# All five queues of a two-layer graph kernel in another order, with the same instructions

## The chip, the cores and the metric

The kernel runs on one core of a Trainium2 chip. The metric is the device time of one execution in microseconds, the median of several runs. Five engines work side by side, each through its own queue in order, and wait for each other by semaphores: TensorE (PE, with its weight loads PEld), VectorE (DVE), ScalarE (ACT), GpSimd (POOL) and SyncE (SP), which issues the DMA transfers.

## What is computed

64 graphs of 256 nodes with 256 features go through two layers. The first is a graph attention layer (applied twice, then normalization, a feed-forward block with ReLU and another normalization), the second a relational attention with 8 heads and four relations, and a feed-forward block with GELU. Cut to what matters:

```python
# layer 0, for h = x, then for the result again
Wh = h @ W
e = leaky_relu(Wh @ a[:F] + swapaxes(Wh @ a[F:], 1, 2))
h = softmax(where(adj > 0, e, NEG), axis=1) @ Wh
# ... then
h = layernorm(x + h)
x = layernorm(h + relu(h @ w_ff1 + b_ff1) @ w_ff2 + b_ff2)
# layer 1
attn = softmax(q @ k.T / sqrt(32))                    # 8 heads
out = sum(attn * (adj == r) @ v_r for r in range(4))
x = layernorm(x + out @ Wo + bo)
x = layernorm(x + gelu(x @ W1 + b1) @ W2 + b2)
```

## The kernel before

Each graph is 256 x 256, two tiles of 128 rows. Matrix products in the projections, the feed-forward blocks and the graph attention are made from three products of split numbers (high by high, high by low, low by high; L305 to L307), so every such operand has a `_hi` half from ScalarE and a `_lo` half from VectorE or GpSimd.

The work on a graph is cut into stages, and one body of the loop does a different stage of each of several graphs. In body t the graph a = t + 1 is in the first layer's feed-forward block (`ff0`), b = t in the second layer's attention (`att1`), c = t + 2 in the graph attention (`gat`), d = t - 1 in the second feed-forward block (`ff1`), e = t + 3 at its start (`nxt`), f = t - 2 at its last normalization (`old`). The bodies run from t = -3 to 65; those from t = 2 to 61 have the parts of ff0, att1, gat, ff1 and old, and t = 3 to 60 are a loop on the device. Each engine has its own body function, `pe_body`, `act_body`, `dve_body`, `pool_body` and `sp_body`, which writes out by hand the order of its steps. Nothing else sets the order: an engine takes its steps one after another, and each waits for the semaphores at its head.

Steps that matter here:

- `pe_up(g, l, m)` makes a quarter of the first feed-forward product, `pe_down(g, l, i, half)` a part of the second. They share the PSUM bank ps_f with the second half of V (`pe_v(b, 1)`) and with two residual sums. So `pe_up(d, 1, 2)` waits until VectorE's `dve_v(b, 1)` has read V out of ps_f (v_set), and `pe_up(c, 0, 0)` until VectorE's `dve_norm` has added what `pe_down(d, 1, 1, 1)` left there (ysum, L865).
- `pe_scores`, `pe_least_turn` and `pe_scores_turned` make the attention scores, take them again transposed and subtract their row's least value; `pe_av_all` and `pe_av_one` multiply attention and masked attention with V. `pe_turn` transposes a normalized graph, `pe_gat_rows`, `pe_gat_cols` and `pe_gat_mix` belong to the graph attention.
- `act_norm_end` scales and shifts a normalization, `act_turned` copies a transposed graph, `act_prob` and `act_sum` are exponentials, `act_hidden` is the ReLU or GELU, `act_gat_exp` the exponential of the graph attention, `act_ao` copies the reciprocal sums.
- `dve_norm(g, n)` adds a residual (L865) and makes the statistics (L869 to L877). `dve_gat_score` is three passes: leaky ReLU (L826), then for either half the sum with the mask and the least value (L833). `dve_v` adds the bias to V (L905), `dve_rec` is a reciprocal (L951), `dve_mask` makes masked attention (L954), `dve_flag` reads into a register whether other edge values than 0 and 1 occur; `dve_mask_more` and `dve_v_more` do work in that case alone, which these inputs don't have. `dve_gat_in` (L807) and `dve_fence` (L811) prepare a loaded graph.
- `pool_rstd(g, n)` is a power and a product (L1097, L1100), `pool_affine(g, n)` a product with the gain and a sum with the shift (L1112, L1115), `pool_hidden` the low half of the feed-forward's middle (L1120), `pool_gat_in` that of a loaded graph (L1093), `pool_rec_wide` a small copy (L1130).

Of the kernel before, what the change touches and what calls it, by code (L numbers as in the profile page):

```python
# [16 lines left out]
def adj_seq_kernel(nc: bass.Bass, x, xT, adjT, p0, p1, vectors, columns, out):  # L17
# [39 lines left out]
    with ctx:  # L57
# [228 lines left out]
        def sp_body(sp, t, nxt, gat, ff0, att1, ff1, old):  # L286

            a, b, c, d, e, f = t + 1, t, t + 2, t - 1, t + 3, t - 2
            if att1:
                sp_edges1(sp, b)  # L290
                sp_reach(sp, b)
            if gat:
                sp_nodes(sp, c)
            if nxt:
                sp_features(sp, e)
                sp_edges0(sp, e)
            if old:
                sp_store(sp, f)


            pass
# [277 lines left out]
        def pe_body(pe, t, nxt, gat, ff0, att1, ff1, old):  # L579
# [17 lines left out]
            if gat:  # L597
                pe_gat_wh1(pe, c, 1)
                if isinstance(t, int) and t == -1:
                    pe_qk_setup(pe)  # L600
            if att1:
                pe_least_turn(pe, b, 1)
            if ff0:
                pe_down(pe, a, 0, 0, 1)
                pe_down(pe, a, 0, 1, 0)
            if ff1:
                pe_turn(pe, d, 2)
            if ff0:
                pe_down(pe, a, 0, 1, 1)
            if att1:  # L610
                pe_scores_turned(pe, b, 1)
                pe_v(pe, b, 0)
                pe_flag(pe, b)
            if ff1:
                pe_up(pe, d, 1, 0)
            if att1:
                pe_v(pe, b, 1)
                pe_v_more(pe, b)
            if ff0:
                pe_turn(pe, a, 1)  # L620
                if isinstance(t, int) and t == -1:
# [16 lines left out]
            if ff1:  # L638
# [101 lines left out]
        def act_body(act, t, nxt, gat, ff0, att1, ff1, old):  # L740

            a, b, c, d, e, f = t + 1, t, t + 2, t - 1, t + 3, t - 2
            if ff0:
                act_hidden(act, a, 0, 0)
            if gat:
                act_gat_exp(act, c, 0)
            if att1:
                act_prob(act, b, 0, 0)
                act_prob(act, b, 0, 1)
            if ff0:  # L750
                act_hidden(act, a, 0, 1)
                act_hidden(act, a, 0, 2)
                act_hidden(act, a, 0, 3)
            if att1:
                act_sum(act, b, 1, 0)
            if ff1:
                act_norm_end(act, d, 2)
            if att1:
                act_sum(act, b, 1, 1)
            if ff1:  # L760
                act_turned(act, d, 2)
            if gat:
                act_gat_pre(act, c, 1)
            if att1:
                act_prob(act, b, 1, 0)
                act_prob(act, b, 1, 1)
            if ff0:
                act_norm_end(act, a, 1)
            if old:
                act_norm_end(act, f, 3)  # L770
            if gat:
                act_gat_wh(act, c, 1)
            if ff0:
                act_turned(act, a, 1)
            if gat:
                act_gat_exp(act, c, 1)
                if isinstance(t, int) and t == -2:
                    act_qkv_setup(act)
                    act_up_setup(act, 1)
                    act_down_setup(act, 1)  # L780
            if ff1:
                act_hidden(act, d, 1, 0)
            if att1:
                act_ao(act, b, 0)
            if ff1:
                act_hidden(act, d, 1, 1)
                act_hidden(act, d, 1, 2)
                act_hidden(act, d, 1, 3)
            if ff0:
                act_qk(act, a)  # L790
            if gat:
# [206 lines left out]
        def dve_body(dve, t, nxt, gat, ff0, att1, ff1, old):  # L998

            a, b, c, d, e, f = t + 1, t, t + 2, t - 1, t + 3, t - 2  # L1000
            if ff0:
                dve_turned(dve, a, 0)
                if isinstance(t, int) and t == -1:
                    dve_rows_setup(dve)
            if gat:
                dve_gat_wh12(dve, c, 0)
            if att1:
                dve_least(dve, b, 0, 1)
                dve_rec(dve, b, 0, 0)
            if ff1:  # L1010
                dve_ao(dve, d, 1)
            if att1:
                dve_least_parts(dve, b, 0)
            if old:
                dve_norm(dve, f, 3)
            if att1:
# [1 line left out]
            if gat:  # L1018
                dve_gat_score(dve, c, 0)
                if isinstance(t, int) and t == -2:  # L1020
                    dve_bias_setup(dve, 0)
            if ff1:
                dve_norm(dve, d, 2)
            if gat:
# [3 lines left out]
                    dve_qkv_lo_setup(dve)  # L1028
            if att1:
                dve_least(dve, b, 1, 0)  # L1030
                dve_least(dve, b, 1, 1)
                dve_least_parts(dve, b, 1)
            if gat:
                dve_gat_wh12(dve, c, 1)
                if isinstance(t, int) and t == -2:
                    dve_qkv_setup(dve)
            if att1:
                dve_least_rows(dve, b, 1)
                dve_adj_top(dve, b)
                dve_mask(dve, b, 0)  # L1040
            if ff1:
                dve_turned(dve, d, 2)
            if att1:
                dve_rec(dve, b, 0, 1)
                dve_rec(dve, b, 1, 0)
                dve_reach(dve, b)
            if ff0:
                dve_norm(dve, a, 1)
            if att1:
                dve_flag(dve, b)  # L1050
                dve_v(dve, b, 0)
            if gat:
                dve_gat_score(dve, c, 1)
            if att1:
                dve_rec(dve, b, 1, 1)
                dve_v(dve, b, 1)
                dve_v_more(dve, b)
            if gat:
                dve_gat_wh(dve, c, 1)
            if att1:  # L1060
                dve_mask_more(dve, b, 0)
# [4 lines left out]
            if nxt:  # L1066
                dve_gat_in(dve, e)
                if isinstance(t, int) and t == -3:
                    dve_both_setup(dve)
                    dve_up_setup(dve, 0)  # L1070
            if gat:
                dve_gat_split(dve, c, 1)
# [4 lines left out]
            if att1:  # L1077
                dve_ao(dve, b, 0)
                dve_mask(dve, b, 1)
                dve_mask_more(dve, b, 1)  # L1080
            if gat:
                dve_norm(dve, c, 0)
            if ff0:
                dve_qk_lo(dve, a)
            if nxt:
                dve_fence(dve, e)
            if ff0:
                dve_least(dve, a, 0, 0)


        def pool_gat_in(pool, g):
# [41 lines left out]
        def pool_body(pool, t, nxt, gat, ff0, att1, ff1, old):  # L1133

            a, b, c, d, e, f = t + 1, t, t + 2, t - 1, t + 3, t - 2
            if ff1:
                pool_rstd(pool, d, 2)
            if ff0:
                pool_hidden(pool, a, 0, 1)
                pool_hidden(pool, a, 0, 2)  # L1140
# [2 lines left out]
                pool_rstd(pool, f, 3)  # L1143
            if ff0:
                pool_rstd(pool, a, 1)
            if att1:
                pool_rec_wide(pool, b, 0)
                pool_rec_wide(pool, b, 1)
            if old:
                pool_affine(pool, f, 3)  # L1150
            if ff1:
                pool_hidden(pool, d, 1, 0)
                pool_hidden(pool, d, 1, 1)
            if nxt:
                pool_gat_in(pool, e)
                if isinstance(t, int) and t == -3:
                    pool_down_setup(pool, 0)
            if gat:
                pool_rstd(pool, c, 0)
            if ff1:  # L1160
# [9 lines left out]
                pool_hidden(pool, c, 0, 0)  # L1170
            if ff0:
                pool_affine(pool, a, 1)


        def rows(w):
# [284 lines left out]
```

## Time and profile before

| | us |
|---|---|
| median of 3 runs | 3078.45 |
| lowest and highest run | 3074.08, 3078.82 |
| profiled execution, its own time | 3077.95 |
| its span, first to last instruction | 3076.2 |
| TensorE busy in the span | 2961.3 |
| ScalarE, VectorE, GpSimd busy | 2435.4, 2364.7, 1822.1 |

The busy times are shares of one execution. An iteration of the loop is read from TensorE's timeline: the first matmul of `pe_scores_turned(b, 0)` (L514 after L575) begins a body.

### The profile page before, as it was taken

How to read it: one execution, taken by the hardware profiler on the slowest of the kernel's cores; microseconds unless marked ns; L12 is line 12 of the kernel's file. 1: busy time of each engine (PE TensorE's matmuls, PEld its weight loads, DVE VectorE, ACT ScalarE, POOL GpSimd, SP SyncE). 2: the span in 40 equal slices, each digit the busy share in tenths (PEclk: the TensorE clock that was granted, in tenths of full speed). 3: DMA queues.
4: the chain of work that ended last, by engine and by line, in shares of the span. 5: the costliest groups of instructions: out<-in, count | busy, mean ns of one | idle time of the engine just before them, and what ended most of it. 6: DMA issues, size and time to landing. Idle time of an engine off the chain costs nothing.

```text
span 3076.2 us, 85870 instructions
## 1 busy us (share of the span) xinstructions
PE 2961.3 (96%) x30308; PEld 2675.5 (87%) x30308; DVE 2364.7 (77%) x5615; ACT 2435.4 (79%) x5962; POOL 1822.1 (59%) x1749
## 2 busy tenths in 40 slices
PE   5799999999999999999999999999999999999996
PEld 5698898898888888888888888888888888888885
DVE  5677787787787787787787787787787787787763
ACT  3588888888888888888888888888888888888874
POOL 3256666666666666666666656656656656656654
PEclk7899999999999999999999999999999999999998
DMA  3000010000010000100100110100110100110100
GB/s 142 22 29 26 31 31 24 31 31 23 32 31 23 32 31 22 32 31 21 33 31 21 33 31 21 34 31 21 34 31 21 34 31 20 34 31 20 34 15 15
DMA packets 101954, 93.68 MB, mean 30 GB/s; under 512 B 14736, under 2 KB 101008, under 8 KB 101776
## 3 DMA queue, kind: packets, MB, share of 16 engines
q1 hardware_dynamic: 101904, 93.00, 9.6%
q8 instruction: 33, 0.54, 0.1%
q14 instruction: 17, 0.14, 0.0%
HBM read 76.17 MB, written 16.78 MB: 30 GB/s over the span
## 4 chain that ended last, share of the span: by engine, by line
PE 94%; DVE 4%; ACT 1%; issue 1%; DVEq 0%; POOL 0%; DMA 0%; POOLq 0%; ACTq 0%; SPq 0%
PE ps_f L305 12%; PE ps_f L307 11%; PE ps_f L306 11%; PE ps_ao L528 8%; PE ps L305 5%; PE ps L306 5%; PE ps L307 5%; PE ps_ao L305 4%; PE ps L494 4%; PE ps L514 4%; PE ps_ao L575 4%; PE ps_g L305 3%; PE ps_g L306 3%; PE ps_g L307 3%; PE ps_ao L306 3%; PE ps_ao L307 3%
## 5 line engine op out<-in xcount | busy, mean ns | idle before, releaser
L1120 POOL TENSOR_TENSOR hid_lo<-hid_full,hid_hi 128x512 fp32r<-128x512 f32 x512 | 681.9, 1341 | 601.3 <-ACT hid_hi L700 600.6
L305 PE MATMUL ps_f<-down_w_hi,hid_hi 128*128 128x256 f32 x2048 | 589.2, 288 | 1.6 <-ACT hid_full L696 1.1
L306 PE MATMUL ps_f<-down_w_lo,hid_hi 128*128 128x256 f32 x2048 | 572.1, 279 | 0.0
L307 PE MATMUL ps_f<-down_w_hi,hid_lo 128*128 128x256 f32 x2048 | 571.8, 279 | 0.0
L714 ACT ACTIVATE ps<-ps,s_least 128x256 f32<-128x256 f32 x1024 | 457.5, 449 | 14.3 <-DVE s_least L932 7.1
L1097 POOL TENSOR_TENSOR rstd<-vareps,neg_half 128x2 f32<-128x2 f32 x256 | 181.4, 708 | 471.6 <-DVE vareps L876 471.6
L307 PEld LDWEIGHTS ps_f<-down_w_hi,hid_lo 128*128 128x128 f32 x2048 | 389.7, 190 | 0.0
L305 PEld LDWEIGHTS ps_f<-down_w_hi,hid_hi 128*128 128x128 f32 x2048 | 386.5, 189 | 2.8 <-ACT hid_full L696 1.2
L306 PEld LDWEIGHTS ps_f<-down_w_lo,hid_hi 128*128 128x128 f32 x2048 | 386.7, 189 | 0.0
L932 DVE TENSOR_REDUCE s_least<-ps 128x4 f32<-128x1024 f32 x256 | 307.3, 1222 | 94.4 <-PE ps L494 94.4
L954 DVE SCALAR_TENSOR_TENSOR masked<-adj_in,prob 128x1024 f32<-128x1024 int32 x256 | 372.3, 1496 | 9.0 <-issue 8.6
L737 ACT ACTIVATE norm<-norm,centre,rstd 128x256 f32<-128x256 f32 x512 | 273.7, 595 | 87.7 <-POOL centre L1100 87.4
L700 ACT ACTIVATE hid_hi<-hid_full 128x512 fp32r<-128x512 f32 x512 | 323.6, 632 | 16.2
L725 ACT ACTIVATE prob<-ps 128x1024 f32<-128x1024 f32 x256 | 248.5, 1024 | 98.2 <-PE ps L518 97.9
L305 PE MATMUL ps_f<-hT_hi,up_w_hi 128*128 128x256 f32 x768 | 219.3, 286 | 39.9 <-DVE norm L865 39.9
L305 PE MATMUL ps<-hT_hi,up_w_hi 128*128 128x256 f32 x768 | 227.0, 296 | 1.5 <-DVE hT_lo L881 1.5
L307 PE MATMUL ps_f<-hT_hi,up_w_lo 128*128 128x256 f32 x768 | 214.5, 279 | 0.0
L306 PE MATMUL ps_f<-hT_lo,up_w_hi 128*128 128x256 f32 x768 | 214.4, 279 | 0.0
L306 PE MATMUL ps<-hT_lo,up_w_hi 128*128 128x256 f32 x768 | 214.3, 279 | 0.0
L307 PE MATMUL ps<-hT_hi,up_w_lo 128*128 128x256 f32 x768 | 214.1, 279 | 0.0
L714 ACT ACTIVATION_READ_ACCUMULATOR ps<-ps,s_least 128x1 f32 x1024 | 213.5, 209 | 0.0
L696 ACT ACTIVATE hid_full<-ps_f,col_vectors 128x256 f32<-128x256 f32 x384 | 158.6, 464 | 62.4 <-PE ps_f L307 62.4
(171 smaller groups left out, 9490.3 us busy)
## 6 DMA issues: line engine op xcount, KB each, us to landing
adj_in<-adj_keys SPq DMA_DIRECT2D x128, 256.0 KB, 2.6
xT_in<-x_features SPq DMA_DIRECT2D x64, 256.0 KB, 2.8
norm<-x_nodes SPq DMA_DIRECT2D x64, 256.0 KB, 2.7
out_nodes<-norm SPq DMA_DIRECT2D x64, 256.0 KB, 2.1
row_vectors<-all_row_vectors SPq DMA_DIRECT2D x1, 1536.0 KB, 11.1
raw_up<-L_w_ff SPq DMA_DIRECT2D x1, 1024.0 KB, 7.9
raw_down<-L_w_ff SPq DMA_DIRECT2D x1, 1024.0 KB, 10.0
raw_v<-L_Wv SPq DMA_DIRECT2D x4, 256.0 KB, 9.7
```

Source lines behind the costliest of these rows:

```text
L305: nc.tensor.matmul(ps_out, left[0], right[0], start=first, stop=False)
L306: nc.tensor.matmul(ps_out, left[0], right[1], start=False, stop=False)
L307: return nc.tensor.matmul(ps_out, left[1], right[0], start=False, stop=last)
L528: done = nc.tensor.matmul(ps_ao[h * DH:(h + 1) * DH, 0, hg * N:(hg + 1) * N], v_sb[:, j, col:col + DH], weights(h, j), start=(first and j ...
L700: act.activation(hid[0][:, 2 * m:2 * m + 2, :], hid_full[:, 2 * m:2 * m + 2, :], ACT.Copy).then_inc(hid_hi[l].sem, 1)
L714: act.activation(ps1[:, h, i * N:(i + 1) * N], ps1[:, h, i * N:(i + 1) * N], ACT.Exp, bias=s_least[:, col:col + 1], scale=-1.0, accum_out= ...
L725: act.activation(prob[hg][:, 2 * m:2 * m + 2, :, :].rearrange("p h c n -> p h (c n)"), ps1[:, 2 * m:2 * m + 2, :], ACT.Exp, scale=-1.0).th ...
L737: act.activation(norm[n][:, i, :], norm[n][:, i, :], ACT.Identity, bias=centre[n][:, i:i + 1], scale=rstd[n][:, i:i + 1]).then_inc(norm_se ...
L932: dve.tensor_reduce(s_least[:, cols], ps1[:, 2 * m:2 * m + 2, :].rearrange("p b (c n) -> p (b c) n", n=N), AX.X, ALU.min).then_inc(s_least ...
L954: return nc.vector.scalar_tensor_tensor(out=masked[:, 2 * m:2 * m + 2, :], in0=edges.unsqueeze(1).broadcast_to([P, 2, C * N]), scalar=scal ...
L1097: pool.tensor_tensor(rstd[n][:], vareps[n][:], neg_half[:], ALU.pow).then_inc(rstd_set[n].sem, 1)
L1120: pool.tensor_tensor(hid[1][:, 2 * m:2 * m + 2, :], hid_full[:, 2 * m:2 * m + 2, :], value(hid[0][:, 2 * m:2 * m + 2, :]), ALU.subtract).t ...
```

## The change

No instruction is added, removed or altered. The five body functions call the same steps in another order. Some calls cross the edge of a body and then have another letter: `dve_qk_lo`, the first `dve_least` and `dve_fence` move from a body's end to the next one's start or middle (a becomes b, e becomes c), `dve_mask_more(b, 1)` likewise, and `pool_rstd(d, 2)` goes from a body's start to the end of the one before, which is the same place in GpSimd's sequence. SyncE's second load of the adjacency is issued one body earlier. What follows is the diff of the body functions, cut where only a setup of the first bodies stands.

```diff
         def sp_body(sp, t, nxt, gat, ff0, att1, ff1, old):
-            if att1:
-                sp_edges1(sp, b)
-                sp_reach(sp, b)
-            if gat:
-                sp_nodes(sp, c)
             if nxt:
                 sp_features(sp, e)
+            if gat:
+                sp_nodes(sp, c)
+            if att1:
+                sp_reach(sp, b)
+            if ff0:
+                sp_edges1(sp, a)
+            if nxt:
                 sp_edges0(sp, e)
@@ pe_body
-            if att1:
-                pe_least_turn(pe, b, 1)
+            if ff1:
+                pe_turn(pe, d, 2)
             if ff0:
                 pe_down(pe, a, 0, 0, 1)
                 pe_down(pe, a, 0, 1, 0)
-            if ff1:
-                pe_turn(pe, d, 2)
+            if att1:
+                pe_least_turn(pe, b, 1)
             if ff0:
                 pe_down(pe, a, 0, 1, 1)
             if att1:
+                pe_v(pe, b, 0)
                 pe_scores_turned(pe, b, 1)
-                pe_v(pe, b, 0)
                 pe_flag(pe, b)
-            if ff1:
-                pe_up(pe, d, 1, 0)
-            if att1:
                 pe_v(pe, b, 1)
                 pe_v_more(pe, b)
+            if ff1:
+                pe_up(pe, d, 1, 0)
@@
-            if ff1:
-                pe_up(pe, d, 1, 3)
             if gat:
                 pe_gat_mix(pe, c, 1)
+            if ff1:
+                pe_up(pe, d, 1, 3)
@@
+            if nxt:
+                pe_gat_rows(pe, e)
             if ff1:
                 pe_down(pe, d, 1, 0, 1)
             if nxt:
-                pe_gat_rows(pe, e)
                 pe_gat_cols(pe, e)
@@ act_body
+            if ff1:
+                act_norm_end(act, d, 2)
+                act_turned(act, d, 2)
             if att1:
                 act_sum(act, b, 1, 0)
-            if ff1:
-                act_norm_end(act, d, 2)
+            if gat:
+                act_gat_pre(act, c, 1)
             if att1:
                 act_sum(act, b, 1, 1)
-            if ff1:
-                act_turned(act, d, 2)
-            if gat:
-                act_gat_pre(act, c, 1)
-            if att1:
-                act_prob(act, b, 1, 0)
-                act_prob(act, b, 1, 1)
-            if ff0:
-                act_norm_end(act, a, 1)
             if old:
                 act_norm_end(act, f, 3)
             if gat:
                 act_gat_wh(act, c, 1)
-            if ff0:
+            if att1:
+                act_prob(act, b, 1, 0)
+            if ff0:
+                act_norm_end(act, a, 1)
                 act_turned(act, a, 1)
             if gat:
                 act_gat_exp(act, c, 1)
+            if att1:
+                act_prob(act, b, 1, 1)
             if ff1:
                 act_hidden(act, d, 1, 0)
-            if att1:
-                act_ao(act, b, 0)
-            if ff1:
                 act_hidden(act, d, 1, 1)
                 act_hidden(act, d, 1, 2)
+            if att1:
+                act_ao(act, b, 0)
+            if ff0:
+                act_qk(act, a)
+            if ff1:
                 act_hidden(act, d, 1, 3)
-            if ff0:
-                act_qk(act, a)
             if gat:
                 act_norm_end(act, c, 0)
+            if att1:
+                act_ao(act, b, 1)
+            if gat:
                 act_turned(act, c, 0)
             if ff0:
                 act_sum(act, a, 0, 0)
-            if att1:
-                act_ao(act, b, 1)
-            if ff0:
                 act_sum(act, a, 0, 1)
@@ pool_body
-            if ff1:
-                pool_rstd(pool, d, 2)
@@
             if ff0:
                 pool_rstd(pool, a, 1)
+            if old:
+                pool_affine(pool, f, 3)
             if att1:
                 pool_rec_wide(pool, b, 0)
                 pool_rec_wide(pool, b, 1)
-            if old:
-                pool_affine(pool, f, 3)
-            if ff1:
-                pool_hidden(pool, d, 1, 0)
-                pool_hidden(pool, d, 1, 1)
             if nxt:
                 pool_gat_in(pool, e)
+            if ff1:
+                pool_hidden(pool, d, 1, 0)
+                pool_hidden(pool, d, 1, 1)
@@
             if ff0:
                 pool_affine(pool, a, 1)
+            if att1:
+                pool_rstd(pool, b, 2)
```

VectorE's body has most of its lines moved. Its steps in a body with all parts, before:

```
turned(a,0) gat_wh12(c,0) least(b,0,1) rec(b,0,0) ao(d,1) least_parts(b,0) norm(f,3)
least_rows(b,0) gat_score(c,0) norm(d,2) gat_wh(c,0) gat_split(c,0) least(b,1,0)
least(b,1,1) least_parts(b,1) gat_wh12(c,1) least_rows(b,1) adj_top(b) mask(b,0)
turned(d,2) rec(b,0,1) rec(b,1,0) reach(b) norm(a,1) flag(b) v(b,0) gat_score(c,1)
rec(b,1,1) v(b,1) v_more(b) gat_wh(c,1) mask_more(b,0) turned(a,1) gat_in(e)
gat_split(c,1) ao(b,0) mask(b,1) mask_more(b,1) norm(c,0) qk_lo(a) fence(e) least(a,0,0)
```

and after:

```
qk_lo(b) mask_more(d,1) least(b,0,0) turned(a,0) least(b,0,1) gat_wh12(c,0)
least_parts(b,0) ao(d,1) fence(c) norm(f,3) least_rows(b,0) gat_score(c,0) rec(b,0,0)
norm(d,2) gat_wh(c,0) gat_split(c,0) least(b,1,0) rec(b,0,1) least(b,1,1) gat_wh12(c,1)
least_parts(b,1) adj_top(b) turned(d,2) mask(b,0) reach(b) least_rows(b,1) norm(a,1)
v(b,0) rec(b,1,0) flag(b) rec(b,1,1) gat_score(c,1) v(b,1) v_more(b) turned(a,1)
gat_wh(c,1) gat_split(c,1) mask_more(b,0) gat_in(e) mask(b,1) ao(b,0) norm(c,0)
```

## Rows read from the trace of the kernel before

**Rows 1.** The page: engines' busy time and share; the chain that ended last.
```profile
PE 2961.3 (96%) x30308; PEld 2675.5 (87%) x30308; DVE 2364.7 (77%) x5615; ACT 2435.4 (79%) x5962; POOL 1822.1 (59%) x1749
...
PE 94%; DVE 4%; ACT 1%; issue 1%; DVEq 0%; POOL 0%; DMA 0%; POOLq 0%; ACTq 0%; SPq 0%
```

**Rows 2.** Waits of TensorE from 300 to 2900 us: total, times, longest.
```profile
PE ps_f L305 <- DVE norm L865: 37.4, 56, 0.7
```

**Rows 3.** Timeline of TensorE, one iteration: start, length, engine, line, operation, tiles.
```profile
1493.76 0.63 PE L514 MATMUL ps<-qk_parts 32*128 32x256 f32 x12
...
1503.29 0.38 PE L503 MATMUL ps<-ident,least_cols 128*128 128x128 f32 x2
...
1515.37 0.28 PE L305 MATMUL ps_f<-hT_hi,up_w_hi 128*128 128x256 f32 x1
...
1516.62 0.28 PE L307 MATMUL ps_f<-hT_hi,up_w_lo 128*128 128x256 f32 x1
...
1536.62 0.36 PE L305 MATMUL ps_f<-hT_hi,up_w_hi 128*128 128x256 f32 x1 [0.67 <-DVE norm L865]
1536.81 0.28 PE L306 MATMUL ps_f<-hT_lo,up_w_hi 128*128 128x256 f32 x1
...
1537.99 0.28 PE L307 MATMUL ps_f<-hT_hi,up_w_lo 128*128 128x256 f32 x1
...
1539.93 0.62 PE L514 MATMUL ps<-qk_parts 32*128 32x256 f32 x12
```

**Rows 4.** Timeline of VectorE, the same iteration.
```profile
1508.44 0.68 DVE L865 TENSOR_TENSOR norm<-ps_f,res 128x512 f32<-128x512 f32 x1
...
1510.41 0.15 DVE L877 TENSOR_REDUCE below<-meanvar 128x2 f32<-128x2 f32 x1
...
1511.60 0.68 DVE L826 SCALAR_TENSOR_TENSOR score<-score 128x512 f32<-128x512 f32 x1
...
1513.76 0.69 DVE L905 TENSOR_TENSOR v_sb<-ps_f,row_vectors 128x512 f32<-128x512 f32 x1 [0.42 <-PE ps_f L307]
1514.37 0.68 DVE L820 TENSOR_TENSOR wh_lo<-ps_g,wh_hi 128x512 fp32r<-128x512 f32 x1
...
1519.89 3.47 DVE L954 SCALAR_TENSOR_TENSOR masked<-adj_in,prob 128x1024 f32<-128x1024 int32 x2
...
1533.97 0.17 DVE L951 RECIPROCAL s_rec<-s_sum 128x4 f32<-128x4 f32 x1
1534.06 0.39 DVE L995 TENSOR_TENSOR ao<-ps_ao,rec_rows 128x256 f32<-128x256 f32 x1
...
1535.78 0.69 DVE L865 TENSOR_TENSOR norm<-ps_f,norm 128x512 f32<-128x512 f32 x1 [1.04 <-PE ps_f L307]
```

**Rows 5.** Timeline of GpSimd, the same iteration.
```profile
1511.34 0.20 POOL L1100 TENSOR_TENSOR centre<-below,rstd 128x2 f32<-128x2 f32 x1
1511.60 0.94 POOL L1130 COPY rec_wide<-s_rec 128x256 f32<-128x256 f32 x1
...
1513.94 1.29 POOL L1112 TENSOR_TENSOR norm<-norm,row_vectors 128x512 f32<-128x512 f32 x1
1515.32 1.29 POOL L1115 TENSOR_TENSOR norm<-norm,row_vectors 128x512 f32<-128x512 f32 x1
...
1522.23 2.28 POOL L1093 TENSOR_TENSOR gT_lo<-xT_in,gT_hi 128x512 fp32r<-128x512 f32 x1
```

**Rows 6.** Timeline of VectorE in the first bodies, 57 to 62 us.
```profile
59.73 1.51 DVE L833 CUSTOM_DVE_ANT_0 score<-score,adj_in 128x256 f32<-128x256 f32 x1
```

**Rows 7.** Timeline of GpSimd in the first bodies, 57 to 62 us.
```profile
56.52 4.44 POOL L1304 TENSOR_TENSOR down_w_lo<-raw_down,down_w_hi 128x512 fp32r<-128x512 f32 x3
```

**Rows 8.** Waits of TensorE in the first 160 us.
```profile
PE ps L503 <- DVE least_cols L942: 3.9, 2, 2.1
```

**Rows 9.** Timeline of ScalarE, the iteration of rows 3.
```profile
1501.86 0.43 ACT L714 ACTIVATE ps<-ps,s_least 128x256 f32<-128x256 f32 x1
...
1503.66 1.10 ACT L737 ACTIVATE norm<-norm,centre,rstd 128x256 f32<-128x256 f32 x2
```

More of the change, by code:

```diff
@@ L600, in pe_body @@
                     pe_qk_setup(pe)
+            if ff1:
+                pe_turn(pe, d, 2)
+            if ff0:
+                pe_down(pe, a, 0, 0, 1)
+                pe_down(pe, a, 0, 1, 0)
             if att1:
@@ L603, in pe_body @@
             if ff0:
-                pe_down(pe, a, 0, 0, 1)
-                pe_down(pe, a, 0, 1, 0)
-            if ff1:
-                pe_turn(pe, d, 2)
-            if ff0:
                 pe_down(pe, a, 0, 1, 1)
             if att1:
+                pe_v(pe, b, 0)
                 pe_scores_turned(pe, b, 1)
-                pe_v(pe, b, 0)
                 pe_flag(pe, b)
+                pe_v(pe, b, 1)
+                pe_v_more(pe, b)
             if ff1:
                 pe_up(pe, d, 1, 0)
-            if att1:
-                pe_v(pe, b, 1)
-                pe_v_more(pe, b)
             if ff0:
@@ L764, in act_body @@
             if att1:
-                act_prob(act, b, 1, 0)
-                act_prob(act, b, 1, 1)
-            if ff0:
-                act_norm_end(act, a, 1)
+                act_sum(act, b, 1, 1)
             if old:
@@ L780, in act_body @@
                     act_down_setup(act, 1)
+            if att1:
+                act_prob(act, b, 1, 1)
             if ff1:
                 act_hidden(act, d, 1, 0)
+                act_hidden(act, d, 1, 1)
+                act_hidden(act, d, 1, 2)
             if att1:
                 act_ao(act, b, 0)
-            if ff1:
-                act_hidden(act, d, 1, 1)
-                act_hidden(act, d, 1, 2)
-                act_hidden(act, d, 1, 3)
             if ff0:
                 act_qk(act, a)
+            if ff1:
+                act_hidden(act, d, 1, 3)
             if gat:
                 act_norm_end(act, c, 0)
+            if att1:
+                act_ao(act, b, 1)
+            if gat:
                 act_turned(act, c, 0)
@@ L1000, in dve_body @@
             a, b, c, d, e, f = t + 1, t, t + 2, t - 1, t + 3, t - 2
+            if att1:
+                dve_qk_lo(dve, b)
+            if ff1:
+                dve_mask_more(dve, d, 1)
+            if att1:
+                dve_least(dve, b, 0, 0)
             if ff0:
@@ L1004, in dve_body @@
                     dve_rows_setup(dve)
+            if att1:
+                dve_least(dve, b, 0, 1)
             if gat:
@@ L1007, in dve_body @@
             if att1:
-                dve_least(dve, b, 0, 1)
-                dve_rec(dve, b, 0, 0)
+                dve_least_parts(dve, b, 0)
             if ff1:
                 dve_ao(dve, d, 1)
-            if att1:
-                dve_least_parts(dve, b, 0)
+            if gat:
+                dve_fence(dve, c)
             if old:
@@ L1021, in dve_body @@
                     dve_bias_setup(dve, 0)
+            if att1:
+                dve_rec(dve, b, 0, 0)
             if ff1:
@@ L1030, in dve_body @@
                 dve_least(dve, b, 1, 0)
+                dve_rec(dve, b, 0, 1)
                 dve_least(dve, b, 1, 1)
-                dve_least_parts(dve, b, 1)
             if gat:
@@ L1037, in dve_body @@
             if att1:
-                dve_least_rows(dve, b, 1)
+                dve_least_parts(dve, b, 1)
                 dve_adj_top(dve, b)
-                dve_mask(dve, b, 0)
             if ff1:
@@ L1043, in dve_body @@
             if att1:
-                dve_rec(dve, b, 0, 1)
-                dve_rec(dve, b, 1, 0)
+                dve_mask(dve, b, 0)
                 dve_reach(dve, b)
+                dve_least_rows(dve, b, 1)
             if ff0:
@@ L1049, in dve_body @@
             if att1:
+                dve_v(dve, b, 0)
+                dve_rec(dve, b, 1, 0)
                 dve_flag(dve, b)
-                dve_v(dve, b, 0)
+                dve_rec(dve, b, 1, 1)
             if gat:
@@ L1054, in dve_body @@
             if att1:
-                dve_rec(dve, b, 1, 1)
                 dve_v(dve, b, 1)
                 dve_v_more(dve, b)
-            if gat:
-                dve_gat_wh(dve, c, 1)
-            if att1:
-                dve_mask_more(dve, b, 0)
             if ff0:
@@ L1065, in dve_body @@
                     dve_qk_bias_setup(dve)
[L1066 to L1070, printed above, removed]
             if gat:
+                dve_gat_wh(dve, c, 1)
                 dve_gat_split(dve, c, 1)
@@ L1077, in dve_body @@
             if att1:
+                dve_mask_more(dve, b, 0)
+            if nxt:
+                dve_gat_in(dve, e)
+                if isinstance(t, int) and t == -3:
+                    dve_both_setup(dve)
+                    dve_up_setup(dve, 0)
+            if att1:
+                dve_mask(dve, b, 1)
                 dve_ao(dve, b, 0)
-                dve_mask(dve, b, 1)
-                dve_mask_more(dve, b, 1)
             if gat:
                 dve_norm(dve, c, 0)
-            if ff0:
[L1084 to L1088, printed above, removed]
         def pool_gat_in(pool, g):
@@ L1172, in pool_body @@
                 pool_affine(pool, a, 1)
+            if att1:
+                pool_rstd(pool, b, 2)
         def rows(w):
```

3 lines of the change are left out of this document (1 added, 2 removed).

## The prediction

> **What bounds the kernel now.** I read the page first: TensorE is busy 96% of the span and holds 94% of the chain that ended last [rows 1]. So only what makes TensorE wait, or changes the pace of its stream, can move the time. Then its waits in the steady stretch: one wait is left, 0.7 us in each of 56 iterations, for the residual sum on VectorE (L865) [rows 2]. Then TensorE's timeline over one iteration: it starts at 1493.76 and the next at 1539.93, 46.17 us, and every iteration of the loop looks the same [rows 3]. I name times as they stand in this iteration; a time beyond 1539.93 is one of the next, less 46.17. The idle stretch ends at 1536.62: the last products of `pe_down(d, 1, 1, 1)` fill the bank ps_f, VectorE adds from 1535.78 for 0.69 us, and `pe_up(c, 0, 0)`, which writes the same bank, starts 0.15 us after that [rows 3, 4].
>
> **What the change moves.** No instruction is added or removed, so TensorE's own sum stays: 46.17 us with the 0.7 us in it. Sum and order go by the profiled execution: 3077.95 us (span 3076.2); the median of the runs shown, 3078.45, is 0.5 us above it.
>
> *TensorE.* The steps around `pe_up(c, 0, 0)` keep their places, and VectorE reaches that residual sum as early as before, since what is put ahead of it (`dve_fence`, the second `dve_least`) fills time in which it waited for TensorE. The 0.7 us stay. The swaps in the middle exchange steps of the same kinds; everything up to `pe_up(d, 1, 2)` is only permuted, so TensorE still comes to that step at 1515.37 [rows 3]. `pe_turn(d, 2)` comes earlier, at 1503.29 [rows 3], and needs ScalarE's `act_norm_end(d, 2)`: ScalarE is free for it at 1501.86 and takes 1.10 us, so it is done at 1502.96, 0.33 us ahead [rows 9]. It costs nothing as long as those 0.33 us stand, and the difference if they don't. `pe_up(d, 1, 0)` keeps its cover from ScalarE's `act_prob(b, 1, 0)`: one V product still lies between `pe_scores_turned(b, 1)` and it. The other moved waits (the second half of V, `pe_gat_rows`, `pe_qk`, the stores and loads on SyncE) have more, because what they wait for is moved up as well. SyncE's load of the next adjacency now waits for `dve_mask_more` one body later, and the load for `dve_fence` and the store queue behind it; their readers come some microseconds after that, so nothing.
>
> *The step that loses its cover* is the second V sum on VectorE, `dve_v(b, 1)`: `pe_up(d, 1, 2)` waits for it, as both use ps_f. Before, it ran at 1513.76 for 0.69 us, some 0.9 us early [rows 3, 4]. Now three things change at once. VectorE does `dve_gat_score(c, 1)` right ahead of it, with no gap for TensorE in it. GpSimd does `pool_affine(f, 3)` right behind `pool_rstd(a, 1)`, where before it did the small `rec_wide` copy. So the score's three passes, which read two tiles of SBUF, and the two halves of the affine meet.
>
> That the two engines wait for each other is in the trace. The `rec_wide` copy that starts together with the score pass takes 0.94 us at 1511.60; GpSimd's 1522.23 subtract takes 2.28 us where the like 1513.94 and 1515.32 take 1.29 [rows 5]. It ends at 1524.51, 1.15 us after the masked pair (end 1523.36) lets go [rows 4, 5]. The other way round, a score pass at 59.73 took 1.51 us: GpSimd's run ended at 60.96 and the pass 0.28 us later, at 61.24 [rows 6, 7]. There the engines alternated, the one that waits first going next.
>
> The walk: the residual sum of `dve_norm(a, 1)` stays at 1508.44, as the same products release it. Its last reduction starts at 1510.41 [rows 4]; `dve_v(b, 0)` follows at about 1510.5 (its V product is now ahead of `pe_scores_turned(b, 1)`, so it waits no more), 0.61 us to the next start (1513.76 to 1514.37), two reciprocals of 0.09 us (1533.97 to 1534.06): the first score pass runs from 1511.3 for 0.68 us, to 1511.98 [rows 4]. GpSimd's centre product starts at 1511.34 and takes 0.20 us; the affine's product is ready at 1511.5 to 1511.6 [rows 5], after the score pass, so it waits to 1511.98 and ends 1.15 us later, 1513.13. The second score pass ends 0.28 us behind it, 1513.41. The affine's sum is ready 0.09 us after its product (1513.94 and 1.29 to 1515.32 [rows 5]), at 1513.22, ahead of the third pass, so it goes next: 1514.56. The third pass ends at 1514.84. `dve_v(b, 1)` starts just before that, 1514.77, and ends at 1515.46; TensorE goes on 0.15 us later [rows 3, 4], at 1515.61 instead of 1515.37: 0.24 us of waiting. After a wait the first product takes 0.19 us to the next (1536.62 to 1536.81) and not 0.11 (1515.37 to 1516.62 has 11 of 0.114) [rows 3]: 0.08 more. I take 0.30 us an iteration. Behind it, ScalarE's exponentials wait some 0.2 us for the third pass, which the 0.3 us that TensorE is late cover.
>
> The bounds: none, if VectorE keeps the port for the third pass (then `dve_v(b, 1)` ends 1.15 us sooner, 1514.3). At the top GpSimd is first: its product ends at 1512.85, the first pass 0.54 us later (0.68 less 0.14, by which a waiting instruction's 1.29 became 1.15), the affine's sum 1.15 us after that at 1514.54, and two passes and the V sum with the hand-overs bring TensorE to some 1516.1: 0.8 us with the slow restart. I take the walk's value, nearer to the order that rows 4 and 5 give.
>
> The Trainium skill (SBUF — State Buffer, section Who interferes with whom) says that a VectorE instruction with two SBUF inputs contends with a GpSimd instruction that reads SBUF, and the same page of the Trainium skill, section SBUF: two separate sides, that the shared pair is an exclusive lock for the whole instruction, the loser blocked. This speaks against the new place of the affine, and the trace agrees that they exclude each other. Taken to the letter a loser would start from nothing, 0.14 us more at each of four hand-overs (1.29 against 1.15), so 0.86 us an iteration and 3127 us; the rows show the shorter 1.15 [rows 4, 5].
>
> *Pace.* Products of 256 columns run at two paces: 0.114 us each from 1515.37 to 1516.62, and 0.118 from 1536.81 to 1537.99 (10 in 1.18) [rows 3], with no wait shown. The slow pace holds from the first masked attention product to the iteration's end, 108 products by the code. The order of steps may flip it either way: at most 108 x 0.004 = 0.45 us less, and about as much more if 72 fast ones and more turned slow. I take zero, and plus or minus 8 us in all for it.
>
> *Ends.* In the first 160 us TensorE waits 3.9 us in two bodies for `least_cols` [rows 8], behind a `dve_least` that sat after a TensorE wait and is moved ahead of it by some 1.2 us. With the drain I take 3 us off in all (between 0 and 5).
>
> *Sum.* 60 bodies have all parts in question (t = 2 to 61): 60 x 0.30 = 18. 3077.95 + 18 - 3 = 3093 us, 0.5% slower.
>
> **Rivals.** (1) *No wait:* the third score pass goes before the affine's sum, or each step of the walk is 0.2 us shorter. For it: the margin missed is 0.24 us only. Against: the hand-overs of rows 4 to 7. Then 3077.95 - 3 = 3075 us, the other side of my forecast. (2) *GpSimd first:* the load of the flag's register in `dve_flag`, now ahead of the score, holds VectorE back by over 0.2 us. For it: the queue must read a register there. Against: it can be read while the V sum runs. 0.8 x 60 = 48: 3123 us. (3) *Pace:* the slow stretch is set by what precedes it, and `pe_gat_rows` behind the transposes lets the stretch behind it run fast, with no wait at the V sum: half of 108 products, 0.22 x 60 = 13, and the 3 us of the ends: 3062 us. For it: after other transposes the stream is fast. Against: it starts behind the attention product, which stays. (4) That the order doesn't take effect is excluded: each engine's rows stand in the order of its queue.
>
> **How the numbers follow.** Forecast 0.50, rival 1 0.25, rival 2 0.13, rival 3 0.12. About 0.2% (6 us) is what a measurement of this kernel can tell from no change. Slower: 0.50 + 0.13 = 0.63; same: 0.25; faster: 0.12. The range of the forecast alone is 3084 to 3103 (0.2 to 0.4 us an iteration, pace and ends). For 8 in 10 it takes in rival 1 and reaches half way to rival 2: 3068 to 3114, leaving out rival 3 and the rest of rival 2.
>
> **What would show it.** In the changed kernel's waits, a second line in each iteration: TensorE waiting for `v_sb` (L905), some 0.1 to 0.2 us; on VectorE, score passes (L833) of about 1.2 and 1.4 us on the second layer where 0.4 stood; on GpSimd, a long L1112. The line for L865 stays at 0.7. If the passes are 0.4 us, rival 1; if the first pass (L826) is long, rival 2; if TensorE's iteration is shorter with the same waits, rival 3. I am wrong if TensorE waits at `pe_turn(d, 2)` or at `pe_up(d, 1, 0)`, where the covers are thin.

## The result and the profile after

| | before | changed |
|---|---|---|
| median, 20 runs each, us | 3077.51 | 3084.96 |
| lowest and highest | 3071.78, 3083.34 | 3078.11, 3090.26 |
| span of the profiled execution | 3076.16 | 3077.49 |

The ratio is 1.0022 with a 95% interval of 1.0015 to 1.0029: 0.2% slower, inside the range of 3068 to 3114 us, but less than half of the 0.5% that was forecast. The page of the changed kernel, against [rows 1]: TensorE and the chain are where they were, while VectorE shows 152 us more of busy time for the same 5615 instructions.

```profile
PE 2970.0 (97%) x30308; PEld 2666.5 (87%) x30308; DVE 2517.2 (82%) x5615; ACT 2440.4 (79%) x5962; POOL 1863.1 (61%) x1749
...
PE 93%; DVE 3%; ACT 1%; issue 1%; DMA 0%; DVEq 0%; POOL 0%; SPq 0%; POOLq 0%; ACTq 0%
```

TensorE's waits from 300 to 2900 us, against [rows 2]: the same single line (lines of code stand one or two further down now). No second one.

```profile
PE ps_f L307 <- DVE norm L866: 37.3, 56, 0.7
```

And yet the iteration has grown. Between first products of the output projection the distance was 46.166 or 46.167 us in every iteration of the loop but the first few; now it is 46.466 to 46.480: 0.31 us more. (In second traces of both kernels it is 46.12 and 46.48.) Where it is can be read from TensorE's timeline of one iteration, which starts at 1486.785 us (the equivalent of [rows 3]):

```profile
1508.25 0.28 PE L308 MATMUL ps<-hT_lo,up_w_hi 128*128 128x256 f32 x1
1508.37 0.28 PE L309 MATMUL ps<-hT_hi,up_w_lo 128*128 128x256 f32 x1
1508.62 0.39 PE L307 MATMUL ps_f<-hT_hi,up_w_hi 128*128 128x256 f32 x1
1508.84 0.28 PE L308 MATMUL ps_f<-hT_lo,up_w_hi 128*128 128x256 f32 x1
1508.96 0.28 PE L309 MATMUL ps_f<-hT_hi,up_w_lo 128*128 128x256 f32 x1
```

From 1508.37 to 1508.62 two starts are 0.25 us apart where their neighbours are 0.12, and the next step is 0.22: that is `pe_up(d, 1, 2)` waiting for its bank for 0.13 us and starting slowly. Since each product is drawn 0.28 us long, a wait shorter than 0.16 us leaves no idle time between the drawn bars, and the view of waits can't list it. Spacings of starts show it.

VectorE (first fence, against [rows 4]) and GpSimd (second, against [rows 5]) at that place:

```profile
1504.28 0.66 DVE L827 SCALAR_TENSOR_TENSOR score<-score 128x512 f32<-128x512 f32 x1
1505.14 1.39 DVE L834 CUSTOM_DVE_ANT_0 score<-score,adj_in 128x256 f32<-128x256 f32 x1 [0.19 <-DVE score L827]
...
1506.46 1.49 DVE L834 CUSTOM_DVE_ANT_0 score<-score,adj_in 128x256 f32<-128x256 f32 x1
...
1507.89 0.68 DVE L906 TENSOR_TENSOR v_sb<-ps_f,row_vectors 128x512 f32<-128x512 f32 x1
```

```profile
1504.41 0.59 POOL L1102 TENSOR_TENSOR centre<-below,rstd 128x2 f32<-128x2 f32 x1
1504.95 1.29 POOL L1114 TENSOR_TENSOR norm<-norm,row_vectors 128x512 f32<-128x512 f32 x1
1506.33 1.35 POOL L1117 TENSOR_TENSOR norm<-norm,row_vectors 128x512 f32<-128x512 f32 x1
1507.62 0.94 POOL L1132 COPY rec_wide<-s_rec 128x256 f32<-128x256 f32 x2
```

In the kernel before, where the affine came later, the first of the two passes took:

```profile
1512.47 0.43 DVE L833 CUSTOM_DVE_ANT_0 score<-score,adj_in 128x256 f32<-128x256 f32 x1 [0.19 <-DVE score L826]
```

This is the forecast walk. GpSimd waits for the first pass (its small product takes 0.59 us, 0.20 before), then the affine's product holds up the second pass, that pass holds up the affine's sum, and the sum the third pass. Counted from the iteration's start the passes end at 19.75 and 21.17 us (forecast 19.65 and 21.08), the V sum ends at 21.78 (21.70), and TensorE goes on at 21.83 (21.85). Two things differ from the walk. The wait at the first hand-over fell on the small product, so the affine's product behind it took its full 1.29 us. And TensorE's own steps, in their new order, bring it to `pe_up(d, 1, 2)` at 21.70 where the walk had 21.61, so of the 0.22 us that this step starts later only 0.13 are waiting.

The rest of the difference lies outside the loop. The trace is split here at the first product of the output projection, its first and its 61st time (before, then changed):

```profile
152.16 2.33 PE L575 MATMUL ps_ao<-o_w,ao 128*128 128x256 f32 x5
...
2922.83 0.59 PE L575 MATMUL ps_ao<-o_w,ao 128*128 128x256 f32 x2
```

```profile
138.10 1.89 PE L577 MATMUL ps_ao<-o_w,ao 128*128 128x256 f32 x8
...
2925.47 0.81 PE L577 MATMUL ps_ao<-o_w,ao 128*128 128x256 f32 x3
```

| us | first traces | second traces (below) |
|---|---|---|
| up to the first output projection | 152.16 to 138.10: -14.1 | 152.18 to 142.18: -10.0 |
| from there to the 61st | 2770.67 to 2787.37: +16.7 | 2767.78 to 2787.64: +19.9 |
| from there to the end | 153.3 to 152.0: -1.3 | 155.3 to 151.9: -3.4 |
| span | +1.3 | +6.4 |

The loop loses what was forecast for it; the ends give back 13 to 15 us, where I had taken 3.

### The profile page after: what moved, and what is told of

Read it like the earlier page. It is cut to its first block, busy times and chain, and to the rows that moved or that the text cites. A ratio compares the mean times of both kernels' runs of the same rounds, so it can differ in the third digit from the quotient of the medians.

```text
span 3077.5 us, 85580 instructions
## 1 busy us (share of the span) xinstructions
PE 2970.0 (97%) x30308; PEld 2666.5 (87%) x30308; DVE 2517.2 (82%) x5615; ACT 2440.4 (79%) x5962; POOL 1863.1 (61%) x1749
## 4 chain that ended last, share of the span: by engine, by line
PE 93%; DVE 3%; ACT 1%; issue 1%; DMA 0%; DVEq 0%; POOL 0%; SPq 0%; POOLq 0%; ACTq 0%
PE ps_f L307 13%; PE ps_f L309 11%; PE ps_f L308 11%; PE ps_ao L530 8%; PE ps L307 5%; PE ps L308 5%; PE ps L309 5%; PE ps L496 4%; PE ps L516 4%; PE ps_ao L307 4%; PE ps_ao L577 3%; PE ps_g L307 3%; PE ps_g L308 3%; PE ps_g L309 3%; PE ps_ao L308 3%; PE ps_ao L309 3%
## 5 line engine op out<-in xcount | busy, mean ns | idle before, releaser
L1122 POOL TENSOR_TENSOR hid_lo<-hid_full,hid_hi 128x512 fp32r<-128x512 f32 x512 | 778.2, 1535 | 429.1 <-ACT hid_hi L702 414.8
L1099 POOL TENSOR_TENSOR rstd<-vareps,neg_half 128x2 f32<-128x2 f32 x256 | 214.3, 837 | 476.7 <-DVE vareps L877 476.7
L716 ACT ACTIVATE ps<-ps,s_least 128x256 f32<-128x256 f32 x1024 | 464.9, 466 | 1.0
L955 DVE SCALAR_TENSOR_TENSOR masked<-adj_in,prob 128x1024 f32<-128x1024 int32 x256 | 392.6, 1574 | 64.1 <-PE ps_ao L530 64.1
L739 ACT ACTIVATE norm<-norm,centre,rstd 128x256 f32<-128x256 f32 x512 | 281.6, 607 | 35.1 <-POOL centre L1102 28.0
L834 DVE CUSTOM_DVE_ANT_0 score<-score,adj_in 128x256 f32<-128x256 f32 x256 | 225.7, 917 | 29.6 <-DVE score L827 29.6
L716 ACT ACTIVATION_READ_ACCUMULATOR ps<-ps,s_least 128x1 f32 x1024 | 231.0, 226 | 0.0
L1095 POOL TENSOR_TENSOR gT_lo<-xT_in,gT_hi 128x512 fp32r<-128x512 f32 x64 | 82.5, 1289 | 236.2 <-DVE gT_hi L808 236.2
```

The lines of the kernel that those rows point to most:

```text
L716: act.activation(ps1[:, h, i * N:(i + 1) * N], ps1[:, h, i * N:(i + 1) * N], ACT.Exp, bias=s_least[:, col:col + 1], scale=-1.0, accum_out= ...
L739: act.activation(norm[n][:, i, :], norm[n][:, i, :], ACT.Identity, bias=centre[n][:, i:i + 1], scale=rstd[n][:, i:i + 1]).then_inc(norm_se ...
L834: dve.tensor_tensor_reduce(out=score[:, j, :], in0=score[:, j, :], in1=fence[:, j, :], scale=1.0, scalar=3.0e38, op0=ALU.add, op1=ALU.min, ...
L955: return nc.vector.scalar_tensor_tensor(out=masked[:, 2 * m:2 * m + 2, :], in0=edges.unsqueeze(1).broadcast_to([P, 2, C * N]), scalar=scal ...
L1122: pool.tensor_tensor(hid[1][:, 2 * m:2 * m + 2, :], hid_full[:, 2 * m:2 * m + 2, :], value(hid[0][:, 2 * m:2 * m + 2, :]), ALU.subtract).t ...
```

## The experiments

**r_before_again and r_after_again: both kernels once more, for their ends.**

> The kernel before once more, for a second trace of its ends. If the 14 us by which the changed kernel is ahead at the first output projection (152.2 against 138.1 us) come from the order of the steps, this trace has it at 150 to 154 us again. If they come from the clock that was granted in the first 150 us of one execution, it may be 5 us or more off. The loop's iteration is 46.167 us by both.

> The changed kernel once more, for a second trace of its ends. Order: first output projection at 136 to 140 us again. Granted clock: up to 145 us or more, and the time nearer to the median of 3085 us than the 3079 us of the first trace. The iteration is 46.475 us by both.

Times 3077.05 and 3083.47 us. The first output projection begins at 152.18 and at 142.18 us: before is where it was, the changed kernel 4 us later than in its first trace, still 10 us ahead. One stretch explains the 4: from the first `raw_q` product to the next `pe_turn` TensorE takes 14.06 and 15.29 us in the two traces of before, 10.99 and 15.00 in those of the changed kernel, with the same work and another granted clock (0.74 and 0.61, 0.96 and 0.72). The old order can have the short stretch too: 10.99 us at 0.95 in the trace of e2 below. So about 10 us are the order's.

**e1: the affine put back.** The changed kernel, with one move on GpSimd undone:

```diff
             if ff0:
                 pool_rstd(pool, a, 1)
-            if old:
-                pool_affine(pool, f, 3)
             if att1:
                 pool_rec_wide(pool, b, 0)
                 pool_rec_wide(pool, b, 1)
+            if old:
+                pool_affine(pool, f, 3)
```

> The changed kernel with pool_affine(f, 3) put back behind the two rec_wide copies; all else as changed. Theory (the affine's two halves and the score passes exclude each other and make dve_v(b, 1) late): the score passes fall from 1.4 us towards 0.4 to 0.8 us, dve_v(b, 1) ends over 0.5 us before TensorE wants ps_f, the iteration falls from 46.475 to about 46.24 us (0.13 of waiting and 0.11 of slow restart gone), the time from 3085 to about 3070 us. Rival (the 0.31 us an iteration comes from the order of TensorE's own steps, their pace and restarts): 46.47 us, 3085 us.

Measured: 3051.19 us, ratio to before 0.9915 (0.9902 to 0.9928), iteration 45.90 us. VectorE:

```profile
1493.16 0.48 DVE L834 CUSTOM_DVE_ANT_0 score<-score,adj_in 128x256 f32<-128x256 f32 x1 [0.19 <-DVE score L827]
...
1493.58 0.60 DVE L834 CUSTOM_DVE_ANT_0 score<-score,adj_in 128x256 f32<-128x256 f32 x1
...
1494.11 0.68 DVE L906 TENSOR_TENSOR v_sb<-ps_f,row_vectors 128x512 f32<-128x512 f32 x1
```

The passes are short, and `dve_v(b, 1)` ends at 1494.79, 1.7 us ahead of `pe_up(d, 1, 2)` at 1496.52. The rival is out: the wait comes from the affine's place. But 0.58 us an iteration came off, not 0.24. The two steps at the wait (`pe_up(d, 1, 1)` and `pe_up(d, 1, 2)`) got 0.20 us shorter; most of the rest is pace. The 60 products behind the first attention product, `pe_gat_mix(c, 1)` to `pe_down(d, 1, 0, 0)`, take 7.17 us before and 7.17 in the changed kernel, and 6.91 here. The three last `pe_down` parts take 0.14 less as well. Starts of the same products in the changed kernel (first) and in e1 (second), 0.118 and 0.113 us apart:

```profile
1513.79 0.28 PE L307 MATMUL ps<-hT_hi,up_w_hi 128*128 128x256 f32 x1
1513.91 0.28 PE L308 MATMUL ps<-hT_lo,up_w_hi 128*128 128x256 f32 x1
1514.03 0.28 PE L309 MATMUL ps<-hT_hi,up_w_lo 128*128 128x256 f32 x1
```

```profile
1501.58 0.28 PE L307 MATMUL ps<-hT_hi,up_w_hi 128*128 128x256 f32 x1
1501.69 0.28 PE L308 MATMUL ps<-hT_lo,up_w_hi 128*128 128x256 f32 x1
1501.80 0.28 PE L309 MATMUL ps<-hT_hi,up_w_lo 128*128 128x256 f32 x1
```

**e2: the affine moved alone, in the kernel before.**

```diff
+            if old:
+                pool_affine(pool, f, 3)
             if att1:
                 pool_rec_wide(pool, b, 0)
                 pool_rec_wide(pool, b, 1)
-            if old:
-                pool_affine(pool, f, 3)
```

> The kernel before with one thing changed: pool_affine(f, 3) ahead of the rec_wide copies. Theory (exclusion of the affine and the score passes): the passes take about 1.4 us, dve_v(b, 1) ends at about 0.7 us after TensorE wants ps_f, the iteration grows from 46.167 to about 46.97 us, the time to about 3125 us. Rival (TensorE's order alone costs the 0.31 us): 46.17 us, 3078 us.

Measured: 3079.76 us, ratio 1.0011 (1.0002 to 1.0019). My theory missed by 45 us. GpSimd's timeline says why, and TensorE's waits (second fence) what came instead:

```profile
1509.41 0.20 POOL L1100 TENSOR_TENSOR centre<-below,rstd 128x2 f32<-128x2 f32 x1
1511.80 1.30 POOL L1112 TENSOR_TENSOR norm<-norm,row_vectors 128x512 f32<-128x512 f32 x1 [2.19 <-ACT norm L737]
```

```profile
PE ps_f L305 <- DVE norm L865: 37.3, 56, 0.7
PE ps_ao L541 <- POOL rec_wide L1130: 10.4, 56, 0.2
```

The affine's input, ScalarE's `act_norm_end(f, 3)`, stands behind two exponentials in the old order, so the affine begins when the passes are over, and only the copies behind it are late. The collision needs ScalarE's new order too. Pace shows here in one execution: iterations of 46.2 us stand beside some of 46.5, with the 60 products at 6.93 (38 of 53 iterations) and at 7.18 us.

**e6: e2 with ScalarE's step moved as well.**

```diff
+            if old:
+                act_norm_end(act, f, 3)
             if att1:
                 act_prob(act, b, 1, 0)
                 act_prob(act, b, 1, 1)
             if ff0:
                 act_norm_end(act, a, 1)
-            if old:
-                act_norm_end(act, f, 3)
```

> The kernel before with pool_affine(f, 3) ahead of the rec_wide copies, as in e2, and ScalarE's act_norm_end(f, 3) ahead of its two exponentials, into the 1.21 us in which it stood idle. It asks whether e2 missed because the affine waited for ScalarE. Theory (yes; with its input there the affine starts at the centre product's end and meets the score passes): the passes take about 1.4 us or the first pass waits, dve_v(b, 1) ends some 0.7 us too late, the iteration grows by 0.65 of waiting and 0.1 of restart to about 46.9 us, 3122 us; less the up to 0.4 us that the pace can give back, 46.5 us and 3098 us. Rival (in the old order of VectorE, with a gap ahead of the V sum, the meeting is hidden): 46.2 us, 3079 us.

Measured: 3124.31 us, ratio 1.0151 (1.0134 to 1.0168), iteration 46.93 us, as the theory has it, with no pace given back. GpSimd, VectorE and TensorE's waits:

```profile
1485.67 1.30 POOL L1112 TENSOR_TENSOR norm<-norm,row_vectors 128x512 f32<-128x512 f32 x1
1487.05 1.62 POOL L1115 TENSOR_TENSOR norm<-norm,row_vectors 128x512 f32<-128x512 f32 x1
```

```profile
1485.78 1.74 DVE L826 SCALAR_TENSOR_TENSOR score<-score 128x512 f32<-128x512 f32 x1
...
1487.70 1.25 DVE L833 CUSTOM_DVE_ANT_0 score<-score,adj_in 128x256 f32<-128x256 f32 x1 [0.19 <-DVE score L826]
...
1489.51 0.65 DVE L905 TENSOR_TENSOR v_sb<-ps_f,row_vectors 128x512 f32<-128x512 f32 x1
```

```profile
PE ps_f L305 <- DVE v_sb L905: 28.1, 56, 0.5
```

Here GpSimd is first, by 0.11 us, so the first pass is held up too: 1.74 us for 0.68. That is the order of the second rival, brought about by the affine's earlier input and not by the flag's register, and its price is the one named there, 0.8 us an iteration: `pe_up(d, 1, 2)` starts 0.66 us later in the iteration and takes 0.13 longer. Two moved steps, one on each of two engines, cost 47 us; the affine's alone cost next to nothing (e2). ScalarE's alone was not tried.

**e3: the V sum ahead of the score passes.** The changed kernel, with VectorE's two steps exchanged and the affine left where the change put it:

```diff
-            if gat:
-                dve_gat_score(dve, c, 1)
             if att1:
                 dve_v(dve, b, 1)
                 dve_v_more(dve, b)
+            if gat:
+                dve_gat_score(dve, c, 1)
```

> The changed kernel with dve_v(b, 1) ahead of dve_gat_score(c, 1) on VectorE; the affine stays where the change put it, so the two engines still meet. Theory (what costs TensorE 0.24 us an iteration is only that the V sum stands behind the slowed score passes): the passes still take over 1 us, dve_v(b, 1) ends about 2 us earlier, the bubble at pe_up(d, 1, 2) goes. The iteration is then 46.23 us if the stream behind the attention product keeps its slow pace (0.118 us a product), 45.9 if it runs fast (0.113) as with the affine moved back; 3070 or 3051 us. Rival (meeting itself is what costs, whoever stands behind it): the gat exponentials come late, TensorE waits at pe_gat_mix(c, 1), 46.5 us or more, 3085 us.

Measured: 3066.18 us, ratio 0.9969 (0.9957 to 0.9981), iteration 46.18 us on average (46.09 to 46.37). The engines still meet (the first pass takes 1.70 us), but the V sum is done 2.3 us earlier in the iteration, and the bubble is gone:

```profile
1499.76 0.69 DVE L906 TENSOR_TENSOR v_sb<-ps_f,row_vectors 128x512 f32<-128x512 f32 x1 [1.09 <-PE ps_f L309]
1500.36 1.70 DVE L827 SCALAR_TENSOR_TENSOR score<-score 128x512 f32<-128x512 f32 x1
```

The 60 products take 6.91 us, as in e1: take the wait away from the new order in either way and the stretch behind it runs at the other pace. A new wait keeps part of the gain:

```profile
PE ps L496 <- DVE qk_parts L925: 9.0, 56, 0.2
```

**e4: VectorE's new order alone, in the kernel before.** The whole of the new `dve_body`, nothing else.

> The kernel before with VectorE's body of the changed kernel; the four other queues as before. It asks where the 10 us come from by which the changed kernel is ahead when its loop starts. Measure: from the first attention score (first pe_scores) to the first output projection, 50.6, 51.3 and 52.4 us with the old order (three traces), 46.1, 46.3 and 45.8 with the new one (three traces). Theory (VectorE's order does it): 46 to 47 us. Rival (TensorE's and ScalarE's order do it): 50 us or more. Iteration by both 46.17 us, plus 0.3 or less by pace.

Measured: 3356.40 us, ratio 1.0902 (1.0886 to 1.0918), iteration about 51 us. The measure of the ends is 45.8 us (100.47 to 146.25): the gain on that measure is VectorE's order. The loop I had misjudged by 4.8 us an iteration. VectorE now stands at `dve_turned(d, 2)` (3.7 us in one iteration, first fence) for ScalarE's `act_turned(d, 2)`, which the old order makes later, with `dve_least_rows(b, 1)` queued behind; TensorE waits for that (second fence):

```profile
1531.75 0.69 DVE L881 TENSOR_TENSOR hT_lo<-ps_ao,hT_hi 128x512 fp32r<-128x512 f32 x1 [3.71 <-ACT hT_hi L689]
```

```profile
PE ps L514 <- DVE least_rows L946: 147.5, 51, 2.9
```

**e5: one swap of VectorE's order, in the kernel before.**

```diff
+            if att1:
+                dve_least(dve, b, 0, 1)
             if gat:
                 dve_gat_wh12(dve, c, 0)
             if att1:
-                dve_least(dve, b, 0, 1)
+                dve_least_parts(dve, b, 0)
                 dve_rec(dve, b, 0, 0)
             if ff1:
                 dve_ao(dve, d, 1)
-            if att1:
-                dve_least_parts(dve, b, 0)
```

> The kernel before with one swap on VectorE: the second dve_least of half 0 ahead of dve_gat_wh12(c, 0), and dve_least_parts ahead of dve_rec and dve_ao. Theory (a wait in the first bodies costs itself and the slow clock that follows it): the two waits of TensorE for least_cols fall from 1.80 and 2.07 to about 0.55 us, the products behind the first of them run at 0.114 us and not at 0.213; from the first attention score to the first output projection 47.6 us where the kernel before has 50.6 to 52.4. Rival (the wait only moves to the next step): 50 us or more. The iteration stays at 46.1 to 46.2 us.

Measured: 3070.81 us, ratio 0.9977 (0.9968 to 0.9986); the measure of the ends is 46.9 us (102.11 to 149.04), the iteration 46.11 to 46.16. TensorE at the first of the two waits, in the second trace of before and in e5:

```profile
106.69 0.69 PE L503 MATMUL ps<-ident,least_cols 128*128 128x128 f32 x2 [1.80 <-DVE least_cols L942]
...
107.82 0.41 PE L306 MATMUL ps_f<-hT_lo,up_w_hi 128*128 128x256 f32 x1
108.03 0.41 PE L307 MATMUL ps_f<-hT_hi,up_w_lo 128*128 128x256 f32 x1
```

```profile
106.65 0.44 PE L503 MATMUL ps<-ident,least_cols 128*128 128x128 f32 x2 [0.56 <-DVE least_cols L942]
...
107.26 0.28 PE L306 MATMUL ps_f<-hT_lo,up_w_hi 128*128 128x256 f32 x1
107.38 0.28 PE L307 MATMUL ps_f<-hT_hi,up_w_lo 128*128 128x256 f32 x1
```

Behind 1.80 us of waiting the products start 0.21 us apart, at the lower clock; behind 0.56 us, 0.12. From the `least_cols` product to the attention scores behind these steps TensorE takes 3.36 us there and 1.96 here, so the longer wait costs itself and 1.40 us more. The other traces agree: the twelve products start within 2.29 to 2.49 us in the four that have the long wait, and within 1.35 to 1.38 us in the seven that have the short one. The granted clock from 106 to 111.5 us is 0.69 in that trace of before; in the changed kernel, from 95.5 to 100 us around the same step, it is 1.00.

**e8: the residual wait filled.** e1 with one more exchange on TensorE:

```diff
-            if gat:
-                pe_up(pe, c, 0, 0)
             if att1:
                 pe_wo(pe, b)
+            if gat:
+                pe_up(pe, c, 0, 0)
```

> The changed kernel with the affine back (e1) and, besides, pe_wo(b) ahead of pe_up(c, 0, 0), so that the output projection fills the 0.7 us in which TensorE waits for the residual sum. If every cover holds the iteration falls from 45.90 by 0.75 us (0.67 of waiting, 0.08 of restart) to 45.15 us, 3006 us. Rival: ScalarE's ReLU of that quarter comes 1.1 us later against TensorE's steps and pushes its exponentials, for which pe_scores(b, 1) waits: TensorE waits there some 0.7 us instead, 45.9 us, 3051 us.

Measured: 3023.69 us, ratio 0.9829 (0.9812 to 0.9845), iteration 45.45 and 45.52 us in turn. Neither case: the 0.67 us are gone, the exponentials are in time, and what is late next is the bank ps_ao, in which the output projection's result still waits for VectorE when `pe_up(a, 0, 1)` wants it:

```profile
PE ps_ao L307 <- DVE norm L866: 21.5, 57, 0.5
```

This version is the best of all: 54 us (1.7%) below the kernel before.

## Why the prediction came out as it did

**The step that lost its cover: right** in mechanism and place; that the size came out so near is partly luck. 0.30 us an iteration were forecast, 0.24 of waiting and 0.08 for the restart. Of the 0.31 measured, 0.13 are the wait and 0.12 the longer step behind it (1.486 against 1.362 us), and 0.06 are what the other steps lost and gained: the walk had TensorE at `pe_up(d, 1, 2)` as early as before, and it comes 0.09 us later. e1 and e3 take the wait away from GpSimd's side and from VectorE's; e6 makes it in the kernel before. The Trainium skill (SBUF — State Buffer, section SBUF: two separate sides) calls the shared pair an exclusive lock with the loser fully blocked. The trace agrees: passes of 0.4 us took 1.39 and 1.49 us in the changed kernel, and the first pass, of 0.68 us, took 1.70 us in e3 and 1.74 us in e6. But the shorter hand-over held too: the affine's sum ended 1.15 us after the second pass let go (1506.53 to 1507.68), so the higher sum drawn from that rule stayed away.

**The ends: the step that failed.** "With the drain I take 3 us off in all (between 0 and 5)" was too small by 10 us or more. I had priced the two waits for `least_cols` by their idle time alone. e5 shows what one swap of VectorE's steps brings in the first bodies: 46.9 us on the measure against 50.6 to 52.4, a good part of it the low clock behind a wait. e4 shows that VectorE's whole order brings the full 5.4 us there (46.0 against 51.4 us, means of three traces each). Ahead of that, from the setup of the first feed-forward weights to the first turned graph, another 1.9 us came off, which I had not priced, and the drain gave 1.3 and 3.4 us. About 3 us more (second traces), ahead of the first attention score, are not traced to a step. With 13 us for the ends in place of 3 the sum would have been 3077.95 + 18 - 13 = 3083 us.

**Pace: near zero between the two kernels, as taken, but not zero once the wait goes.** I treated it as a risk of its own. e1 and e3 show that in the new order it changes with the very wait that I had found: without it, in e1, the new order runs 0.27 us an iteration under the old one. In the old order the wait is not what sets it: the stretch is slow without a wait (before) and with one (e6). So the first rival, no wait, was mispriced: I wrote 3075 us, and e1, which is nearest to that case, gives 3051.

**TensorE's thin covers held.** There is no wait at `pe_turn(d, 2)` or at `pe_up(d, 1, 0)`, and the 0.7 us at L866 stayed. The sign that I named for the waits, a second line for `v_sb`, did not appear, since 0.13 us is below what that view can list; it does appear in e6, where the wait is longer.

## What to carry to other kernels

Before you price a collision of two engines, look at what each instruction waits for itself: the same move of the affine costs next to nothing (e2) or 47 us (e6), by the place of its input on a third engine. Price the first and the last bodies apart from the loop, and count a wait there with the slow clock behind it (1.80 us of waiting cost 1.40 us more here). In a stream that has no gaps look at the distances of the starts: a wait too short for the view of waits cost 0.25 us an iteration here, with the slow step behind it.

## What the runs showed of the hardware

Products of 256 columns have two paces, 0.113 and 0.118 us, at a granted clock of 1.00. A stretch keeps its pace over dozens of products and changes it at a short wait, between steps or a few products into a step. In e2 the step ahead of the attention product, with the wait behind it, lasted 1.700 us in the iterations with the slow stretch and 1.705 to 1.713 in those with the fast one, so a difference of some 10 ns goes with the one or the other pace. What sets the pace is not settled; that it is worth 0.3 (e2) to 0.4 us (e1) an iteration, more than the 0.13 us of the wait itself, is measured.
